# Routing one-hots: four row masks a step move from VectorE to GpSimd

## The chip, the cores and the metric

One core of a Trainium2 chip runs one program. The metric is the time of one execution on the device in microseconds (us), the median of several runs. The engines of the core are TensorE (PE in the profile, its weight loads PEld), VectorE (DVE), ScalarE (ACT), GpSimd (POOL) and SyncE (SP), which here only issues transfers. Each engine runs its own list of instructions in order; they are tied together by semaphores.

## The reference

A block of cross-attention, then a block of eight experts of which each token uses two. There are 16 batches of 256 tokens with 256 features. Cut to what matters:

```python
x = x + xattn(layernorm(x), ctx, ctx, ...)        # 120 keys per batch
h = layernorm(x)
logits = h @ Wr.T + br                            # (tokens, 8)
topk_vals, topk_idx = top_k(logits, 2)
topk_w = softmax(topk_vals)
for e in range(8):
    cw = sum(topk_w * (topk_idx == e), axis=-1)
    out += cw * (gelu(h @ W1[e].T + b1[e]) @ W2[e].T + b2[e])
z = layernorm(out + h, eps=1e-12) * ln_w + ln_b
return x + z
```

## The kernel before

The kernel has three stages. In the first it runs attention, the router and the splitting of the expert weights into a high and a low f16 part, batch by batch. In the second it runs 39 blocks of tokens through the experts: tokens are gathered by expert with indirect transfers, and results are added into a table in memory the same way. The third stage is the last layernorm. The change is in the first stage only.

The first stage is a software pipeline of steps t. In step t a batch b = t is measured (statistics of its layernorm), b = t - 1 is projected, b = t - 2 attends, b = t - 3 is measured anew for the second norm (renorm), b = t - 4 is routed (logits, top two), and b = t - 5 is published: each token gets its place in the list of its experts. Steps 8 to 15 are a hardware loop of two steps a turn; the others are written out. A publish happens in steps 5 to 20 (16 of them), a norm in steps 0 to 18. Each engine has its own function `step` that lists its work in a fixed order, and that order is what sets the order of work around the change:

- VectorE: maximum of the scores (L1060), statistics (L1074), slots (L1079, L1082), aggregates (bn_aggr, L1089, which signal `stats_ready`), the sum that gives `slots` (L1094), low part 0 of the weights (L1045, one helper for all low parts), `seat_row` and `seat_unit` (L1098, L1099: the slot number modulo 128 and divided by 128), the value bias (L1102), then four times a `hot_row` (L1107) and a `hot_unit` (L1108), then the reciprocal (L1113), the logits (L1117), low part 1 (L1045 again), the top two (L1123, L1135), the attention's sum (L1129), low part 2, the one-hots of the experts (L1141, L1148).
- GpSimd: it waits for `stats_ready` and makes the norm in four instructions (L511, L512, L514, L516; L514 is a power), which signal `rn_ready`. If the step publishes, it then makes the gates: `gap` (L530), which signals `gate_diff`; after ScalarE's exponential five more instructions (L532 to L544), the last of which writes `cw`.
- ScalarE: copies and exponentials of the attention, high part 0 of the weights (L893, one helper for all), further copies; then it waits for `gate_diff` and takes the exponential of `gap` (L937), then high part 1 (L893), the normalised rows (L899) after `rn_ready`, high part 2 and the second normalised rows. A low part on VectorE waits for its high part on ScalarE (`whi_ready`), and that for TensorE's transposes (L684).
- TensorE: among much else the router's matmuls (L765), the attention's output (L772), transposes of weights (L684), then, after `hot_ready`, four matmuls of `hot_row` by `hot_unit` (L778) that add each token's code at its place in `b_seats`, and signal `seats_mm`. The next step begins with the scores (L704).

`hot_row[i]` is 128 x 128 in f16: a row of numbers 0 to 127 compared with the partition's `seat_row`. `hot_unit[i]` is 128 x 256 in f16: 0 to 255 compared with `seat_unit`, times the token's code. Both lie in parts of `w2hi` that aren't filled yet, one set for all steps, so that they may be rewritten only when the matmuls of the step before are done. `alone` and `at_least` are waits on a semaphore; `alone` adds a counting instruction behind the wait.

Of the kernel before, what the change touches and what calls it, by code (L numbers as in the profile page):

```python
# [23 lines left out]
ALU = mybir.AluOpType  # L24
# [3 lines left out]
P = 128  # L28
# [11 lines left out]
def alone(eng, sem, n, tally):  # L40


    if not (isinstance(n, int) and n <= 0):
        eng.wait_ge(sem, n)
        eng.sem_inc(tally, 1)


def build(nc, x, ctx_in, Wq, bq, Wk, bk, Wv, bv, Wr, br, W1, b1, W2, b2, ln_w, ln_b, out):
# [5 lines left out]
    TJ = SQ // P  # L54
    NT = NB * TJ
    TOK = NB * SQ
    TOPK = 2
# [23 lines left out]
    with ExitStack() as stack:  # L81
# [3 lines left out]
        def sem(name):  # L85
            return stack.enter_context(nc.semaphore(name))
# [198 lines left out]
        rank_mm = sem("rank_mm")  # L285
        rank_kept = sem("rank_kept")
        hot_ready = sem("hot_ready")
        seats_mm = sem("seats_mm")
        seats_ready = sem("seats_ready")
        spare_ready = sem("spare_ready")  # L290
# [52 lines left out]
        SLOTTED = 5  # L343
# [134 lines left out]
        def _(pool):  # L478
# [39 lines left out]
            def step(t, u, measure, project, attend, renorm, route, publish, after, keep):  # L518
                if measure is not None or renorm is not None:
                    w = slice(0 if measure is not None else 1, 2 if renorm is not None else 1)  # L520
                    at_least(pool, xn_ready, min(t - 1, NB) if isinstance(t, int) else t - 1)
                    at_least(pool, xn2_ready, t - 4)
                    alone(pool, stats_ready, t + 1, tally_pool)
                    norm(t, mv[u][:, w, :, 0], mv[u][:, w, :, 1], nmu[u][:, w, :], ve[u][:, w, :], minus_half[:, w, :],
                         rn[u][:, w, 0, :], rn[u][:, w, 1, :], EPS_LN, rn_ready)
                if publish is not None:
                    m, p = publish
                    k = 2 * m + p
                    alone(pool, top_self, TOPS * k + TOPS, tally_pool)
                    nc.gpsimd.tensor_tensor(gap[:, :], mx[p][:, :, 1], mx[p][:, :, 0], ALU.subtract).then_inc(gate_diff, 1)  # L530
                    alone(pool, gate_exp, k + 1, tally_pool)
                    nc.gpsimd.tensor_scalar(gate_sum[:, :], gap[:, :], 1.0, None, ALU.add).then_inc(gate_self, 1)  # L532
                    alone(pool, gate_self, 4 * k + 1, tally_pool)
                    nc.gpsimd.tensor_tensor(gate2[:, :, 0], gate_sum[:, :], minus_one[:, :], ALU.pow).then_inc(gate_self, 1)
                    alone(pool, gate_self, 4 * k + 2, tally_pool)
                    nc.gpsimd.tensor_tensor(gate2[:, :, 1], gap[:, :], gate2[:, :, 0], ALU.mult).then_inc(gate_self, 1)
                    alone(pool, gate_self, 4 * k + 3, tally_pool)
                    nc.gpsimd.tensor_tensor(gate_oh[:, :, :, :].rearrange("p j k e -> p (j k) e"),
                                            oh[p][:, :, :, :].rearrange("p j k e -> p (j k) e"),
                                            gate2[:, :, :].rearrange("p j k -> p (j k)").unsqueeze(2).to_broadcast([P, TJ * TOPK, E]),  # L540
                                            ALU.mult).then_inc(gate_self, 1)
                    alone(pool, gate_self, 4 * k + 4, tally_pool)
                    at_least(pool, cw_stored[p], 16 * m)
                    nc.gpsimd.tensor_tensor(cw[p][:, :, :], gate_oh[:, :, 0, :], gate_oh[:, :, 1, :], ALU.add).then_inc(gated, 1)  # L544
# [90 lines left out]
        def _(pe):  # L635
# [58 lines left out]
            def step(t, u, measure, project, attend, renorm, route, publish, after, keep):  # L694
# [79 lines left out]
                transpose_group(t, project, 2)  # L774
                if publish is not None:
                    pe.wait_ge(hot_ready, k2 + 1)
                    for i in range(TJ * TOPK):
                        ins = nc.tensor.matmul(b_seats, hot_row[i], hot_unit[i], start=False, stop=True,  # L778
                                               skip_group_check=True)
                    ins.then_inc(seats_mm, 1)  # L780
# [241 lines left out]
        def _(dve):  # L1022
# [28 lines left out]
            def step(t, u, measure, project, attend, renorm, route, publish, after, keep):  # L1051
# [43 lines left out]
                low_part(t, project, 0)  # L1095
                if publish is not None:
                    dve.wait_ge(slot_self, SLOTTED * k + 4)
                    nc.vector.tensor_scalar(seat_row[:, :], slots[:, :], P - 1, None, ALU.bitwise_and)  # L1098
                    nc.vector.tensor_scalar(seat_unit[:, :], slots[:, :], P.bit_length() - 1, None, ALU.arith_shift_right).then_inc(slot_self, 1)  # L1099
                if project is not None:  # L1100
# [2 lines left out]
                if publish is not None:  # L1103
                    at_least(dve, seats_mm, k)
                    dve.wait_ge(slot_self, SLOTTED * k + 5)
                    for i in range(TJ * TOPK):
                        nc.vector.tensor_scalar(hot_row[i], seat_iota[:, 0:P], seat_row[:, i:i + 1], None, ALU.is_equal)  # L1107
                        ins = nc.vector.tensor_scalar(hot_unit[i], seat_iota[:, :], seat_unit[:, i:i + 1],  # L1108
                                                      codes[:, bass.ds(TJ * k + i // TOPK, 1)], ALU.is_equal, ALU.mult)
                    ins.then_inc(hot_ready, 1)  # L1110
# [228 lines left out]
```

## Time and profile before

| | us |
|---|---|
| median of 3 runs | 662.89 |
| lowest, highest | 661.45, 666.85 |
| the profiled execution | 666.81 |
| its span in the trace | 665.1 |
| VectorE busy, of the span | 447.3 (67%) |
| GpSimd busy, of the span | 321.2 (48%) |
| TensorE busy, of the span | 563.7 (85%) |

The page and the trace come from one execution. Times are counted from the start of its span. A timeline lists instructions in order of time; in brackets stands how long the engine had been idle before, and what released it ("issue": nothing that the profile shows). An "x4" merges four like instructions.

### The profile page before, as it was taken

What the parts mean: (1) busy time and instruction counts of PE and PEld (TensorE: products, weight loads), DVE (VectorE), ACT (ScalarE), POOL (GpSimd) and SP (SyncE); (2) the same over time, 40 slices, a digit from 0 to 9 for tenths busy, and PEclk for the clock granted to TensorE, in tenths of its full rate; (3) what the DMA queues carried; (4) which work ended last, traced back from release to release, by engine and by line L of the source; (5) the groups of instructions that cost most, each with busy time, mean ns of one, the idle gap of its engine ahead of it and who ended that gap; (6) DMA issues with size and microseconds to landing.
All of it is one profiled execution on the core that took longest, in us unless ns stands there. A gap on an engine that the chain in (4) does not pass through costs nothing.

```text
span 665.1 us, 18107 instructions
## 1 busy us (share of the span) xinstructions
PE 563.7 (85%) x4873; PEld 496.8 (75%) x4874; DVE 447.3 (67%) x1360; ACT 284.6 (43%) x699; POOL 321.2 (48%) x501
## 2 busy tenths in 40 slices
PE   5999888987847999999999999999999999994000
PEld 4788787876636989898989898989989898773000
DVE  2489989899774666666757575757575756552585
ACT  1687767775334333334342424343333333331342
POOL 3024433343323356565646555555555455523696
PEclk9999999899558999999999999999999999999555
DMA  7366665556323123232323232333233332322833
GB/s 215 88 195 194 188 206 175 157 170 211 97 81 121 25 51 49 48 51 45 55 41 56 43 59 40 50 48 56 40 56 43 53 41 34 54 31 23 248 133 126
DMA packets 56916, 61.49 MB, mean 92 GB/s; under 512 B 9480, under 2 KB 52432, under 8 KB 56752
## 3 DMA queue, kind: packets, MB, share of 16 engines
q1 hardware_dynamic: 38896, 37.94, 18.7%
q0 software_dynamic: 13632, 18.91, 18.4%
q10 hardware_dynamic: 4352, 4.20, 1.9%
q8 instruction: 18, 0.29, 0.2%
q14 instruction: 18, 0.15, 0.1%
HBM read 39.00 MB, written 22.02 MB: 92 GB/s over the span
## 4 chain that ended last, share of the span: by engine, by line
PE 64%; DVE 11%; POOL 7%; issue 6%; ACT 3%; DMA 2%; DVEq 1%; POOLq 0%; ACTq 0%; SPq 0%
PE bank L816 11%; PE bank L818 9%; PE bank L817 9%; PE bank L838 9%; PE bank L839 9%; PE bank L840 9%; PE bank L795 2%; POOL w1hi L623 2%; DVE st L1074 2%; PE bank L684 2%; POOL rn L514 2%; DMA sums_dram<-xn,mt 1%; POOL w1lo L616 1%; ACT w1hi L893 1%; PE bank L765 1%
## 5 line engine op out<-in xcount | busy, mean ns | idle before, releaser
L976 ACT ACTIVATE stage<-bank,mt 128x256 f32<-128x256 f32 (+1 forms) x312 | 125.0, 452 | 179.0 <-PE bank L818 152.8
L579 POOL DMA_INDIRECT sums_dram<-xn,mt x71 | 114.2, 1608 | 131.1 <-DVE xn L1236 115.5
L816 PE MATMUL bank<-xnt,w1hi 128*128 128x256 f16 (+1 forms) x624 | 164.4, 265 | 7.2 <-DVE xnt L1209 3.7
L817 PE MATMUL bank<-xnt,w1hi 128*128 128x256 f16 (+1 forms) x624 | 163.8, 264 | 0.0
L818 PE MATMUL bank<-xnt,w1lo 128*128 128x256 f16 (+1 forms) x624 | 163.7, 264 | 0.0
L838 PE MATMUL bank<-w2hi,stage 128*128 x568 | 154.9, 273 | 2.4 <-DVE xn L1236 2.2
L839 PE MATMUL bank<-w2lo,stage 128*128 x568 | 154.8, 273 | 0.0
L840 PE MATMUL bank<-w2hi,stage 128*128 x568 | 154.8, 273 | 0.0
L1218 DVE CAST stage<-stage 128x512 f16<-128x512 f32 (+1 forms) x156 | 74.1, 475 | 114.4 <-PE bank L840 113.7
L1220 DVE TENSOR_TENSOR stage<-stage 128x512 f16<-128x512 f32 (+1 forms) x156 | 102.1, 654 | 5.4
L563 POOL DMA_INDIRECT xg<-tokens_dram,mt x71 | 75.4, 1062 | 50.2 <-PE bank L795 30.9
L816 PEld LDWEIGHTS bank<-xnt,w1hi 128*128 x624 | 61.1, 98 | 20.1 <-issue 9.4
L817 PEld LDWEIGHTS bank<-xnt,w1hi 128*128 x624 | 61.3, 98 | 6.1
L818 PEld LDWEIGHTS bank<-xnt,w1lo 128*128 x624 | 61.1, 98 | 6.3
L838 PEld LDWEIGHTS bank<-w2hi,stage 128*128 128x128 f16 x568 | 55.5, 98 | 10.4 <-issue 4.5
L839 PEld LDWEIGHTS bank<-w2lo,stage 128*128 128x128 f16 x568 | 55.6, 98 | 6.4
L840 PEld LDWEIGHTS bank<-w2hi,stage 128*128 128x128 f16 x568 | 55.6, 98 | 6.3
L966 ACT CAST xnt<-bank 128x512 f16<-128x512 f32 (+1 forms) x39 | 21.4, 548 | 76.2 <-PE bank L795 76.2
L684 PE MATMUL bank<-ident,stage 128*128 128x128 f32 x256 | 45.4, 312 | 9.6 <-DVE w2lo L1045 9.0
L511 POOL TENSOR_SCALAR nmu<-mv 128x4 f32<-128x4 f32 (+1 forms) x19 | 4.6, 243 | 89.5 <-DVE mv L1089 78.9
L684 PEld LDWEIGHTS bank<-ident,stage 128*128 128x128 f32 x256 | 35.6, 162 | 13.4 <-DVE w2lo L1045 9.2
L558 POOL COPY mt<-mt 128x2 int32 (+1 forms) x39 | 34.3, 880 | 6.3 <-issue 6.3
(183 smaller groups left out, 907.8 us busy)
## 6 DMA issues: line engine op xcount, KB each, us to landing
stage<-in_L_ffn_W_dram SPq DMA_DIRECT2D x16, 768.0 KB, 5.0
x<-in_x_dram SPq DMA_DIRECT2D x16, 256.0 KB, 5.0
tokens_dram<-xn SPq DMA_DIRECT2D x16, 256.0 KB, 2.2
sums_dram<-xn SPq DMA_DIRECT2D x16, 256.0 KB, 2.7
stage<-in_L_ffn_W_dram SPq DMA_DIRECT2D x16, 256.0 KB, 3.5
w1hi<-sums_dram SPq DMA_DIRECT2D x16, 256.0 KB, 3.8
out_dram<-w1hi ACTq DMA_DIRECT2D x16, 256.0 KB, 2.4
ctx_sb<-in_ctx_dram SPq DMA_DIRECT2D x16, 120.0 KB, 4.4
```

The lines of the kernel that those rows point to most:

```text
L563: nc.gpsimd.indirect_dma_start(out=xg[p][:, t, :], out_offset=None, in_=tokens_dram, in_offset=bass.IndirectOffsetOnAxis(ap=gidx[p][:, t:t ...
L579: nc.gpsimd.indirect_dma_start(out=sums_dram, out_offset=bass.IndirectOffsetOnAxis(ap=sidx[p][:, t:t + 1], axis=0), in_=y_sb[p][:, t, :], ...
L684: ins = nc.tensor.transpose(b_w[w][:, q * P:(q + 1) * P], stage[p][:, col:col + P], ident[:, :])
L816: nc.tensor.matmul(dst, w1hi[:, col], xhi[:, k, 0:bt], start=(k == 0), stop=False)
L817: nc.tensor.matmul(dst, w1hi[:, col], xlo[:, k, 0:bt], start=False, stop=False)
L818: ins = nc.tensor.matmul(dst, w1lo[:, col], xhi[:, k, 0:bt], start=False, stop=(k == KD - 1))
L838: nc.tensor.matmul(f_y[t], hhi[:, h], w2hi[:, col], start=(c == 0), stop=False)
L839: nc.tensor.matmul(f_y[t], hhi[:, h], w2lo[:, col], start=False, stop=False)
L840: ins = nc.tensor.matmul(f_y[t], hlo[:, h], w2hi[:, col], start=False, stop=(c == KF - 1))
L976: ins = nc.scalar.activation(h32[:, c * bt:(c + 1) * bt], f_h[q][:, (c % 2) * bt:(c % 2 + 1) * bt], ACT.Gelu, bias=b1s[p][:, c:c + 1], sca ...
L1218: nc.vector.tensor_copy(hhi[:, s], h32[:, s]).then_inc(hhi_ready, 1)
L1220: nc.vector.tensor_tensor(hlo[:, s], h32[:, s], hhi[:, s], ALU.subtract).then_inc(split_ready, 1)
```

## The change

The comparison that makes the four `hot_row` tiles of a step is taken out of VectorE's loop and put on GpSimd, behind the norm and ahead of the gates. GpSimd waits there until `seat_row` and `seat_unit` are written and until the seat matmuls of the step before are done, and signals a new semaphore, `hot_row_ready`. TensorE waits for it ahead of the seat matmuls, and VectorE waits for the last step's signal before it overwrites `seat_row`. VectorE keeps the four `hot_unit` instructions. What is computed is the same.

```diff
+        hot_row_ready = sem("hot_row_ready")
...
                     norm(t, mv[u][:, w, :, 0], mv[u][:, w, :, 1], nmu[u][:, w, :], ve[u][:, w, :], minus_half[:, w, :],
                          rn[u][:, w, 0, :], rn[u][:, w, 1, :], EPS_LN, rn_ready)
+                if publish is not None:
+                    k = 2 * publish[0] + publish[1]
+                    alone(pool, slot_self, SLOTTED * k + 5, tally_pool)
+                    alone(pool, seats_mm, k, tally_pool)
+                    for i in range(TJ * TOPK):
+                        ins = nc.gpsimd.tensor_scalar(hot_row[i], seat_iota[:, 0:P], seat_row[:, i:i + 1], None, ALU.is_equal)
+                    ins.then_inc(hot_row_ready, 1)
...
                     pe.wait_ge(hot_ready, k2 + 1)
+                    pe.wait_ge(hot_row_ready, k2 + 1)
...
                     dve.wait_ge(slot_self, SLOTTED * k + 4)
+                    at_least(dve, hot_row_ready, k)
                     nc.vector.tensor_scalar(seat_row[:, :], slots[:, :], P - 1, None, ALU.bitwise_and)
...
                     for i in range(TJ * TOPK):
-                        nc.vector.tensor_scalar(hot_row[i], seat_iota[:, 0:P], seat_row[:, i:i + 1], None, ALU.is_equal)
                         ins = nc.vector.tensor_scalar(hot_unit[i], seat_iota[:, :], seat_unit[:, i:i + 1],
                                                       codes[:, bass.ds(TJ * k + i // TOPK, 1)], ALU.is_equal, ALU.mult)
```

## Rows read from the trace of the kernel before

**Rows 1.** Busy time by windows: window, its length, engines' busy us, PE clock, DMA, GB/s.
```profile
140.00:160.00 20.00, 17.46 (x147) 15.63 (x146) 19.05 (x95) 14.14 (x41) 7.09 (x21) 1.00 0.64 189
160.00:180.00 20.00, 15.20 (x92) 12.75 (x90) 17.19 (x90) 7.77 (x18) 8.74 (x28) 0.65 0.46 143
```
**Rows 2.** Timeline of one step: start us, length us, engine, line, operation, [idle before].
```profile
134.36 0.38 DVE L1089 BATCH_NORM_AGGREGATE mv<-st 128x2 f32<-128x6 f32 x4
...
135.49 0.16 DVE L1099 TENSOR_SCALAR seat_unit<-slots 128x4 int32<-128x4 int32 x1
...
135.89 0.24 DVE L1107 TENSOR_SCALAR w2hi<-seat_iota,seat_row 128x128 f16<-128x128 f16 x1
136.05 0.34 DVE L1108 TENSOR_SCALAR w2hi<-seat_iota,seat_unit,codes 128x256 f16<-128x256 f16 x1
...
136.31 0.25 DVE L1107 TENSOR_SCALAR w2hi<-seat_iota,seat_row 128x128 f16<-128x128 f16 x1
...
136.67 0.20 POOL L516 TENSOR_TENSOR rn<-nmu,rn 128x4 f32<-128x4 f32 x1
...
136.90 0.20 POOL L530 TENSOR_TENSOR gap<-mx 128x2 f32<-128x2 f32 x1
...
137.12 0.20 ACT L937 ACTIVATE gap<-gap 128x2 f32<-128x2 f32 x1 [2.05 <-POOL gap L530]
...
137.30 0.60 ACT L893 ACTIVATE w2hi<-bank 128x512 f32 x1
...
138.05 0.69 DVE L1045 SCALAR_TENSOR_TENSOR w2lo<-bank,w2hi 128x512 f32 x1 [0.26 <-ACT w2hi L893]
...
138.39 0.60 PE L778 MATMUL bank<-w2hi 128*128 128x256 f16 x4
...
143.37 0.38 DVE L1089 BATCH_NORM_AGGREGATE mv<-st 128x2 f32<-128x6 f32 x4
```
**Rows 3.** VectorE's waits from 50 to 172 us: waited for, total us, times, longest.
```profile
DVE w1lo L1045 <- ACT w1hi L893: 2.3, 8, 0.5
DVE w2lo L1045 <- ACT w2hi L893: 1.7, 6, 0.3
```
**Rows 4.** Timeline of VectorE at two places where TensorE's clock was low.
```profile
83.88 0.41 DVE L1060 TENSOR_REDUCE top<-bank 128x2 f32<-128x240 f32 x1 [0.55 <-PE bank L704]
...
120.88 0.69 DVE L1045 SCALAR_TENSOR_TENSOR w2lo<-bank,w2hi 128x512 f32 x1 [0.35 <-ACT w2hi L893]
```
**Rows 5.** Timelines and one line's durations (ns min/median/max): what GpSimd's instructions cost.
```profile
1.41 0.20 POOL L483 MEMSET upto<- 128x128 bf16 x1
1.55 0.10 POOL L484 MEMSET minus_one<- 128x2 f32 x1
...
2.20 0.28 POOL L489 TENSOR_SCALAR_AFFINE_SELECT before<-before 128x128 bf16<-128x128 bf16 x1
2.45 0.28 POOL L491 TENSOR_SCALAR_AFFINE_SELECT upto<-upto 128x128 bf16<-128x128 bf16 x1
...
620.84 0.26 POOL L613 TENSOR_SCALAR w1lo<-w1lo 128x4 f32<-128x4 f32 x1 [6.98 <-DVE w1lo L1291]
621.07 0.23 POOL L614 TENSOR_SCALAR w1lo<-w1lo 128x4 f32<-128x4 f32 x1
...
626.35 2.34 DVE L1297 TENSOR_TENSOR w1hi<-w1hi,x 128x512 f32<-128x512 f32 x2 [1.48 <-POOL w1hi L623]
627.50 0.68 POOL L613 TENSOR_SCALAR w1lo<-w1lo 128x4 f32<-128x4 f32 x1
...
L623 POOL TENSOR_TENSOR w1hi<-w1hi,ctx_sb x15: 1262/1264/1707, 625.0 to 657.9; 128x512 f32<-128x512 f32 x15
```
**Rows 6.** Timeline of the last two publish steps (t = 19 and t = 20).
```profile
172.78 0.16 DVE L1099 TENSOR_SCALAR seat_unit<-slots 128x4 int32<-128x4 int32 x1
...
175.04 0.68 DVE L1045 SCALAR_TENSOR_TENSOR w1lo<-bank,w1hi 128x512 f16<-128x512 f32 x1
...
180.92 1.04 PE L778 MATMUL bank<-w2hi 128*128 128x256 f16 x4 [1.47 <-DVE w2hi L1108]
```

## The prediction

> **What bounds the kernel now.** I read in this order: the busy time by windows, the timeline of one step, the waits of VectorE, then rows that can price the new instructions.
>
> The busy shares alone tempt one to think that the change must help. In the stage that routes tokens, roughly 50 to 190 us, VectorE is busy 19.05 of 20 us and GpSimd 7.09 of 20 [rows 1]. VectorE looks like the bound and GpSimd like the idle helper. The timeline decides whether that is so.
>
> Take the step whose norm begins with the aggregate at 134.36 us and follow who releases whom [rows 2]. VectorE's bn_aggr ends at 134.74. GpSimd then makes the norm, whose last product starts at 136.67 and ends at 136.87, and the first instruction of the gates (gap, L530) follows at 136.90. ScalarE takes the exponential of gap at 137.12, after 2.05 us of waiting for it. Only then, in ScalarE's program order, comes its high part of the weights (137.30). VectorE's low part L1045 starts at 138.05 after an idle 0.26 us, waiting for that high part. From there VectorE works nearly without a pause to the next aggregate at 143.37. The loop is VectorE, GpSimd, ScalarE, VectorE: 3.31 us from the end of the aggregate to L1045 (138.05 - 134.74) and 5.70 us from L1045 to the end of the next aggregate (143.75 - 138.05), 9.01 us in all. GpSimd is busy a third of the time, and yet its stretch from norm to gap lies wholly on the path. All that VectorE does between 134.74 and 137.79 (138.05 less the idle 0.26), the one-hots included, runs beside this stretch and is done before it.
>
> This isn't one step's accident. Between 50 and 172 us VectorE waits 14 times for a high part, 4.0 us in all [rows 3]. One of the 14 is a second low part, at 120.88 [rows 4]. The other 13 are the first low part in 13 of the 14 steps that have both a norm and a publish (t = 5 to 18); in the fourteenth the two sides tie.
>
> **The change part by part.** (a) Four instructions a step leave VectorE. Today a hot_row starts at 135.89, the hot_unit behind it at 136.05, and the next hot_row at 136.31 [rows 2]. A row thus takes 0.16 us of VectorE's time (its 0.24 us overlaps its neighbour), 0.64 us a step, 10.2 us over 16 publish steps. All of it lies in the stretch that already ends early, so I put its gain at nothing: it turns into waiting at L1045. If GpSimd and ScalarE no longer covered it, it would be worth up to those 10.2 us.
>
> (b) Four instructions a step arrive on GpSimd, between the last product of the norm and gap. Each reads 128 f16 per partition and compares them with a scalar from memory; GpSimd has no such instruction in this trace. Lower bound: affine selects of 128x128, with one input and one output, start 0.25 us apart (2.20 to 2.45) [rows 5]. Upper bound: a product with two inputs of 128x512 takes 1.264 us and a tiny one 0.20 us, so 2.08 ns an element, and 128 elements make 0.47 us [rows 2, 5]. In between, 128x4 instructions of the same operation start 0.23 us apart (620.84 to 621.07), and the memset's step from 2 to 128 elements (0.10 to 0.20 us) adds 0.10: 0.33 us [rows 5]. The new instruction is nearest to this last one in shape, but it also fetches its scalar from SBUF, and compares rather than fills. So I go most of the way to the upper bound: 0.42 us.
>
> The Trainium skill (GPSIMD Engine Reference, Engine selection) says that one-input elementwise work runs there at roughly line rate; with the 1.2 GHz of its table of specifications, 128 elements would take an estimated 0.107 us, as the memset rows bear out. With that on 0.23 us the sum below would be 4.5 us smaller.
>
> What is queued behind the four counts, not their busy time. On GpSimd it is gap. For gap waits ScalarE's exponential, and behind that stand ScalarE's high part, both normalisations and its second high part. For the high part waits VectorE's L1045, and behind it stands the rest of the step up to the next aggregate. Nothing in this chain has room. The path grows by 4 x 0.42 = 1.68 us and, for the two added waits, some 0.05 us (today GpSimd gets past the wait ahead of gap in 0.03 us, 136.87 to 136.90) [rows 2]. That is 1.73 us in each of 14 steps, 24.2 us.
>
> (c) The waits themselves. GpSimd's wait for the seat units is covered: they end at 135.65, the norm at 136.87 [rows 2]. Its wait for the last step's seat matmuls, and VectorE's for the last step's hot rows, point a whole step back. TensorE's new wait stands ahead of the seat matmuls, at 138.39 today [rows 2]; rows that are ready by 138.6 hold it 0.2 us. Behind it TensorE has scores and transposes for the next step; what VectorE and ScalarE need of them is itself needed 1.7 us later. I price it at nothing.
>
> (d) What comes off. Two steps of before were held partly by TensorE at its lower clock: VectorE waited 0.55 us at 83.88 and 0.35 us at 120.88 [rows 4]. A longer GpSimd stretch swallows these waits: minus 0.9 us.
>
> (e) The last two publish steps have no norm. In t = 19 gap did not depend on the slots; now it stands behind rows that need seat_unit, ready at 172.94 [rows 6]. With rows until 174.7, exponential until 175.1 and high part until 175.7, the low part goes from 175.04 [rows 6] to about 175.8, of which perhaps 0.2 us is left at the step's end. In t = 20 the seat matmuls at 180.92 had waited 1.47 us for VectorE's one-hots [rows 6]; shorter VectorE work lets them start perhaps 0.2 us sooner. Together nothing.
>
> Sum: 24.2 - 0.9 = +23.3 us, all before 190 us; the expert stage and the last norm keep their lengths. The profiled execution took 666.8 us (span 665.1), 3.9 above the median of 662.9 and at the upper end of the three runs. The sum is a difference inside it, so I add it to the median: 686 us. With 0.25 us an instruction (1.05 us a step) it is 14.7 - 0.9 = +13.8, 677 us; with 0.47 us (1.93 a step) 27.0 - 0.9 = +26.1, 689 us.
>
> **The rivals.**
> A. VectorE's own stretch sets the step, and the change is faster. Place: the 3.05 us from 134.74 to 137.79. For it: VectorE is busy 95% in the window, and 0.26 us of waiting could be the mere flight of a signal. It decides if the way over gap has 1.73 us of room in each step. Against it: ScalarE, in order, sat idle 2.05 us before gap and began the high part 0.18 us later, and its high part ended (137.90) 0.15 us ahead of L1045 [rows 2]: no room. It would give 662.9 - 10.2, 653 us.
> B. The rows cost no more than memsets of 128 elements, a start every 0.14 us (1.41 to 1.55) [rows 5]: 0.61 us a step, 8.5 - 0.9 = +7.6, 670 us, close to no difference. Nothing that reads is so cheap here.
> C. The rows are far dearer. While VectorE ran two products with two inputs in SBUF (from 626.35, 2.34 us), GpSimd's 128x4 instruction at 627.50 took 0.68 us in place of 0.26 [rows 5]. At 0.68 us each it is 2.77 us a step, 38.8 - 0.9 = +37.9, 701 us. Against it: by 136.9 VectorE is at its last units and then reads PSUM; and today the product at 136.67 and gap take their usual 0.20 us beside hot_units [rows 2].
> The Trainium skill (SBUF — State Buffer, Who interferes with whom) says that a VectorE instruction with two SBUF inputs, or one in a 2-port mode, shuts GpSimd out for its whole length. The 0.68 us agrees for two inputs; the 0.20 us beside hot_units shows no such cost for these.
> D. TensorE's clock. With steps of 10.7 us TensorE idles more. From 160 to 180 us, busy 15.2 of 20, it was granted 0.65, against 1.00 from 140 to 160 [rows 1]: 1.2 GHz for most of the time. At 1.2 GHz the seat matmuls take 1.04 us in place of 0.60 [rows 2, 6]. The low stretches of before cost 0.35 to 0.55 us each [rows 4]; if ten more of the steps caught one at 0.5 us, that adds 5 us: 691 us.
>
> **How the numbers follow.** The forecast (the rows on the path at 0.25 to 0.5 us each): 0.68. D: 0.12. C: 0.10. B: 0.06. A: 0.04. The range leaves out A, B and the dearer half of C, and holds the rest: 676 to 698. About 1% (6.6 us) is what a measurement of this kernel can tell from no change. Slower by over 1%: the forecast, C, D and a small part of B, 0.92. Within 1%: the rest of B, 0.05. Faster by over 1%: most of A, 0.03.
>
> **What would show it.** Right: gap starts 3.9 us after the aggregate's end in place of 2.16; ScalarE's idle before L937 goes from 2.05 to 3.8 us; VectorE's idle before its first L1045 goes from 0.26 to about 2.6 us (0.26 + 0.64 + 1.73), some 35 us in the stage in place of 4; norms start 10.7 us apart; the expert stage keeps its length. Wrong: norms still start 9 us apart (A); rows closer than 0.2 us (B) or spaced over 0.6 us (C); TensorE rather than ScalarE ends VectorE's waits (D).

## The result and the profile after

| | before | after |
|---|---|---|
| median, us | 664.43 (4 runs) | 699.28 (4 runs) |
| lowest, highest | 661.45, 666.85 | 697.6, 701.42 |
| the profiled execution | 666.81 | 699.05 |
| its span in the trace | 665.1 | 697.2 |
| VectorE busy | 447.3 | 437.6 |
| GpSimd busy | 321.2 | 364.1 |

The kernel before was timed once more here, beside the kernel after, and its median of four is 664.43 us. The medians differ by 34.9 us (a ratio of 1.0525); the ratio estimated from the single runs is 1.0543, with a 95% interval of 1.051 to 1.0576. Predicted were +23.3 us, 686 us. The measured time lies 1.3 us above the range (676 to 698).

First the windows of the kernel after, with the columns of [rows 1].

```profile
140.00:160.00 20.00, 15.55 (x111) 12.77 (x109) 12.59 (x60) 10.35 (x28) 11.45 (x27) 0.91 0.46 143
160.00:180.00 20.00, 16.89 (x114) 14.98 (x114) 13.46 (x66) 10.93 (x31) 9.79 (x23) 0.83 0.47 146
```

In the stage that routes tokens VectorE is busy 12.59 us of 20 where it was busy 19.05 [rows 1]. The engine that looked like the bound has lost a third of its share, and the kernel is slower. GpSimd went from 7.09 to 11.45.

One step says why. This is the timeline of the kernel after, over the step whose aggregate starts at 152.28 us, with the columns of [rows 2].

```profile
152.28 0.38 DVE L1098 BATCH_NORM_AGGREGATE mv<-st 128x2 f32<-128x6 f32 x4
...
153.41 0.17 DVE L1109 TENSOR_SCALAR seat_unit<-slots 128x4 int32<-128x4 int32 x1
...
153.81 1.11 DVE L1117 TENSOR_SCALAR w2hi<-seat_iota,seat_unit,codes 128x256 f16<-128x256 f16 x4
...
154.59 0.20 POOL L517 TENSOR_TENSOR rn<-nmu,rn 128x4 f32<-128x4 f32 x1
...
154.95 2.36 POOL L532 TENSOR_SCALAR w2hi<-seat_iota,seat_row 128x128 f16<-128x128 f16 x4 [0.16 <-issue]
...
157.27 0.20 POOL L538 TENSOR_TENSOR gap<-mx 128x2 f32<-128x2 f32 x1
...
157.46 0.60 PE L787 MATMUL bank<-w2hi 128*128 128x256 f16 x4 [0.98 <-POOL w2hi L532]
157.50 0.20 ACT L946 ACTIVATE gap<-gap 128x2 f32<-128x2 f32 x1 [4.50 <-POOL gap L538]
157.68 0.60 ACT L902 ACTIVATE w2hi<-bank 128x512 f32 x1
...
158.43 0.69 DVE L1054 SCALAR_TENSOR_TENSOR w2lo<-bank,w2hi 128x512 f32 x1 [3.15 <-ACT w2hi L902]
```

The last product of the norm starts at 154.59 and gap at 157.27: 2.68 us, where it was 0.23 (136.67 to 136.90) [rows 2]. Each step has 2.45 us more between the two. The four rows fill 2.32 us of it (154.95 to 157.27), 0.58 us each. ScalarE waits 4.50 us ahead of gap's exponential, where it waited 2.05. VectorE waits 3.15 us ahead of the low part, where it waited 0.26 [rows 2]. New is a wait of TensorE of 0.98 us ahead of the seat matmuls.

The waits of VectorE from 50 to 190 us of the kernel after:

```profile
DVE w1lo L1054 <- ACT w1hi L902: 18.5, 6, 3.1
DVE w2lo L1054 <- ACT w2hi L902: 18.4, 6, 3.2
```

Together 36.9 us in 12 waits, one in each of the steps t = 5 to 16, where [rows 3] has 4.0 us in 14 waits over t = 5 to 18. The waits of t = 17 and t = 18, behind this window, are 2.3 and 2.8 us: 42.0 us for the same 14 steps. And the price of one row, as min, median and max of its 64 instances in the kernel after:

```profile
L532 POOL TENSOR_SCALAR w2hi<-seat_iota,seat_row x64: 595/602/646, 50.2 to 212.9; 128x128 f16<-128x128 f16 x64
```

**Where the 34.9 us are.** I take three marks: the norm of t = 5, the norm of t = 18, and the first matmul of the expert stage. After:

```profile
48.28 0.24 POOL L512 TENSOR_SCALAR nmu<-mv 128x4 f32<-128x4 f32 x1 [6.44 <-DVE mv L1098]
...
195.42 0.24 POOL L512 TENSOR_SCALAR nmu<-mv 128x2 f32<-128x2 f32 x1 [2.52 <-DVE mv L1098]
...
235.08 0.28 PE L825 MATMUL bank<-xnt,w1hi 128*128 128x256 f16 x1 [1.92 <-DVE xnt L1218]
```

and before:

```profile
50.44 0.24 POOL L511 TENSOR_SCALAR nmu<-mv 128x4 f32<-128x4 f32 x1 [6.43 <-DVE mv L1089]
...
166.83 0.24 POOL L511 TENSOR_SCALAR nmu<-mv 128x2 f32<-128x2 f32 x1 [2.15 <-DVE mv L1089]
...
202.55 0.28 PE L816 MATMUL bank<-xnt,w1hi 128*128 128x256 f16 x1 [1.96 <-DVE xnt L1209]
```

Between the first two lie 13 periods of the pipeline: 116.4 us before, 147.1 after, +30.7 or 2.37 us a period. Between the last two lie the end of t = 18 and the two publish steps that have no norm: 35.7 us before, 39.7 after, +3.9. What follows is 462.6 before (665.1 - 202.55) and 462.1 after. The start is 2.2 us earlier in this execution of after; it varies from 46.7 to 50.4 us over the kernels of the table below, with no order that follows the edits.

These two stretches are what the experiments are read by. In the table, "median" is the kernel's median less that of the kernel before in the same comparison.

| kernel | 13 periods, us | tail, us | sum less before | median less before |
|---|---|---|---|---|
| before | 116.4 | 35.7 | | |
| after | 147.1 | 39.7 | +34.7 | +34.9 |
| kept_and_added | 147.7 | 40.3 | +35.9 | +34.1 |
| two_rows | 133.6 | 36.7 | +18.2 | +17.4 |
| gap_before_rows | 122.7 | 40.8 | +11.4 | +10.2 |
| after_gap_early | 120.0 | 39.7 | +7.6 | +9.3 |
| gap_early_seats_late | 112.5 | 39.7 | +0.1 | +1.5 |
| tail_on_vector | 147.0 | 35.8 | +30.8 | +29.6 |
| before_gap_early | 114.2 | 35.7 | -2.2 | -1.8 |
| before_gap_early_seats_late | 114.2 | 35.8 | -2.2 | -3.8 |
| combined_tail_on_vector | 113.2 | 35.7 | -3.3 | -4.7 |

The two last columns agree within 1.9 us everywhere, so the effect of each edit is in these stretches to within 2 us. Each trace is one execution; where two kernels of the table are compared with each other, the columns can differ by up to 3 us (gap_early_seats_late and before_gap_early_seats_late: 2.3 us apart in the traces, 5.3 in the medians).

### The profile page after: what moved, and what is told of

Same layout as the page of the kernel before. It is cut to its first block, busy times and chain, and to the rows that moved or that the text cites. A ratio compares the mean times of both kernels' runs of the same rounds, so it can differ in the third digit from the quotient of the medians.

```text
span 697.2 us, 18177 instructions
## 1 busy us (share of the span) xinstructions
PE 572.9 (82%) x4873; PEld 499.1 (72%) x4874; DVE 437.6 (63%) x1296; ACT 284.3 (41%) x699; POOL 364.1 (52%) x565
## 4 chain that ended last, share of the span: by engine, by line
PE 59%; POOL 12%; DVE 10%; issue 8%; ACT 3%; DMA 2%; DVEq 1%; POOLq 0%; ACTq 0%; SPq 0%
PE bank L825 10%; PE bank L827 9%; PE bank L826 9%; PE bank L847 9%; PE bank L848 9%; PE bank L849 9%; POOL w2hi L532 4%; PE bank L804 2%; POOL w1hi L631 2%; DVE st L1083 2%; POOL rn L515 2%; DMA sums_dram<-xn,mt 1%; POOL w1lo L624 1%; PE bank L692 1%; ACT w1hi L902 1%
## 5 line engine op out<-in xcount | busy, mean ns | idle before, releaser
L571 POOL DMA_INDIRECT xg<-tokens_dram,mt x71 | 79.0, 1113 | 49.8 <-PE bank L804 30.5
L692 PE MATMUL bank<-ident,stage 128*128 128x128 f32 x256 | 47.8, 323 | 9.7 <-DVE w2lo L1054 9.0
L692 PEld LDWEIGHTS bank<-ident,stage 128*128 128x128 f32 x256 | 37.1, 168 | 15.1 <-DVE w2lo L1054 10.2
L1054 DVE SCALAR_TENSOR_TENSOR w1lo<-bank,w1hi 128x512 f16<-128x512 f32 (+1 forms) x32 | 21.9, 686 | 36.2 <-ACT w1hi L902 36.2
```

Of the source, the lines that this page charges most:

```text
L571: nc.gpsimd.indirect_dma_start(out=xg[p][:, t, :], out_offset=None, in_=tokens_dram, in_offset=bass.IndirectOffsetOnAxis(ap=gidx[p][:, t:t ...
L692: ins = nc.tensor.transpose(b_w[w][:, q * P:(q + 1) * P], stage[p][:, col:col + P], ident[:, :])
```

## The experiments

**1. Is the work taken from VectorE worth anything?** VectorE makes the four rows as before; GpSimd makes four more into a spare place, so that it has the new work and VectorE loses none.

```diff
-                        ins = nc.gpsimd.tensor_scalar(hot_row[i], seat_iota[:, 0:P], seat_row[:, i:i + 1], None, ALU.is_equal)
+                        ins = nc.gpsimd.tensor_scalar(spare_row[:, i * P:(i + 1) * P], seat_iota[:, 0:P], seat_row[:, i:i + 1], None, ALU.is_equal)
...
+                        nc.vector.tensor_scalar(hot_row[i], seat_iota[:, 0:P], seat_row[:, i:i + 1], None, ALU.is_equal)
                         ins = nc.vector.tensor_scalar(hot_unit[i], ...)
```

> VectorE keeps its four hot_rows, and GpSimd makes four rows of the same form at the same place into a tile that nothing reads, with the same waits. Theory 1 (the added GpSimd time is on the path, the removed VectorE time is worth nothing): the time of the changed kernel, 697 to 702 us, and VectorE's idle ahead of its first low part 0.64 us shorter than the 3.15 us there. Theory 2 (the removed VectorE work did give time back, and the rows cost more than the net shows): up to 10 us more than the changed kernel, 705 to 710. Theory 3 (the rows are slow because VectorE's f16 one-hots hold a port): rows that now run beside more of these take longer than 2.36 us for four.

Measured: 699.78 us (698.88 to 702.02), ratio 1.0521 (1.0483 to 1.0559). That is the time of the changed kernel. VectorE's waits for a high part in its trace:

```profile
DVE w1lo L1055 <- ACT w1hi L903: 15.8, 6, 2.7
DVE w2lo L1055 <- ACT w2hi L903: 15.7, 6, 2.7
```

They are 31.5 us where the kernel after has 36.9: each of the 12 is shorter by 0.45 us, most of the 0.64 us of the rows put back, and the periods stay nearly as long (147.7 us for 13; ten of them are 0.06 to 0.14 us longer). So the removal of VectorE's rows buys 0.1 us a step at most, and the loss is GpSimd's.

Here VectorE's rows and GpSimd's run at the same time for a moment, which tests contention:

```profile
155.76 0.25 DVE L1118 TENSOR_SCALAR w2hi<-seat_iota,seat_row 128x128 f16<-128x128 f16 x1
155.93 0.34 DVE L1119 TENSOR_SCALAR w2hi<-seat_iota,seat_unit,codes 128x256 f16<-128x256 f16 x1
156.07 2.43 POOL L533 TENSOR_SCALAR w2hi<-seat_iota,seat_row 128x128 f16<-128x128 f16 x4 [0.16 <-issue]
156.18 0.37 DVE L1118 TENSOR_SCALAR w2hi<-seat_iota,seat_row 128x128 f16<-128x128 f16 x1
156.47 0.38 DVE L1119 TENSOR_SCALAR w2hi<-seat_iota,seat_unit,codes 128x256 f16<-128x256 f16 x1
```

GpSimd's four take 2.43 us in place of 2.36. VectorE's row takes 0.37 in place of 0.25 and its unit 0.38 in place of 0.34. The engines disturb one another by a tenth of a microsecond or two a step. They overlap for 0.8 us only; that the 0.58 us a row doesn't come from such an overlap is shown by experiment 4.

**2. Does the place matter, or the amount?** GpSimd does the same work, but gap goes ahead of the four rows.

```diff
+                if publish is not None:
+                    alone(pool, top_self, TOPS * k + TOPS, tally_pool)
+                    nc.gpsimd.tensor_tensor(gap[:, :], mx[p][:, :, 1], mx[p][:, :, 0], ALU.subtract).then_inc(gate_diff, 1)
                 if publish is not None:
                     k = 2 * publish[0] + publish[1]
                     alone(pool, slot_self, SLOTTED * k + 5, tally_pool)
...
-                    alone(pool, top_self, TOPS * k + TOPS, tally_pool)
-                    nc.gpsimd.tensor_tensor(gap[:, :], mx[p][:, :, 1], mx[p][:, :, 0], ALU.subtract).then_inc(gate_diff, 1)
```

> The changed kernel with gap moved ahead of the four rows, still behind the norm. Theory 1 (what costs is that ScalarE's in-order list waits for gap): the loop over ScalarE has its old length, and what remains is TensorE held at the seat matmuls, rows ready 2.6 us after the norm, some 1.2 us later than it came there before, of which 0 to 1 us a step reaches VectorE: 663 to 680 us. Rival (what costs is TensorE's new wait, or GpSimd's time as such): no change from the changed kernel, 697 to 702 us.

Measured: 675.89 us (675.61 to 677.15), ratio 1.0163 (1.0131 to 1.0194). Some 25 of the 35 us are gone (ratio 1.0543 to 1.0163) with not one instruction fewer. The rest has another owner. From this kernel's trace:

```profile
129.26 0.60 PE L790 MATMUL bank<-w2hi 128*128 128x256 f16 x4 [1.13 <-POOL w2hi L537]
129.98 1.12 PE L715 MATMUL bank<-work,xnt 128*128 128x120 f32 x8
...
131.14 0.41 DVE L1072 TENSOR_REDUCE top<-bank 128x2 f32<-128x240 f32 x1 [0.69 <-PE bank L715]
```

TensorE stands before the seat matmuls until the rows are there, the scores behind them come late, and VectorE's maximum of the scores waits for these (5.8 us in 12 waits from 50 to 190 us). In the changed kernel this second chain lies hidden behind the first. Here the first has its old length again (VectorE, rid of its rows, still waits 0.65 us for the high part ahead of its low part at 127.59), and the late scores come on top: 0.48 us a wait, and a period of 9.44 us where before has 8.95.

**3. Half the amount.** Rows 0 and 1 stay on GpSimd, rows 2 and 3 go back to VectorE.

```diff
-                    for i in range(TJ * TOPK):
+                    for i in range(2):
                         ins = nc.gpsimd.tensor_scalar(hot_row[i], seat_iota[:, 0:P], seat_row[:, i:i + 1], None, ALU.is_equal)
...
+                        if i >= 2:
+                            nc.vector.tensor_scalar(hot_row[i], seat_iota[:, 0:P], seat_row[:, i:i + 1], None, ALU.is_equal)
```

> Rows 0 and 1 on GpSimd, rows 2 and 3 stay on VectorE. Theory 1 (0.58 us a row in each of 14 steps, plus 0.12 us for the waits): 14 x (1.17 + 0.12) - 0.9 = +17 us, 680 to 683 us. Rival (a fixed cost of the handover, such as the waits, dominates): nearly as slow as four rows, over 690 us.

Measured: 683.02 us (680.83 to 684.34), ratio 1.0265 (1.0225 to 1.0305): half of the loss for half of the rows. One step of its trace:

```profile
133.83 0.27 POOL L517 TENSOR_TENSOR rn<-nmu,rn 128x4 f32<-128x4 f32 x1
...
134.18 1.36 POOL L532 TENSOR_SCALAR w2hi<-seat_iota,seat_row 128x128 f16<-128x128 f16 x2
...
135.51 0.19 POOL L538 TENSOR_TENSOR gap<-mx 128x2 f32<-128x2 f32 x1
...
135.73 0.20 ACT L946 ACTIVATE gap<-gap 128x2 f32<-128x2 f32 x1 [3.25 <-POOL gap L538]
```

The way from the product to gap is 1.68 us, 1.45 more than before, and a period is 1.33 us longer (133.6 - 116.4, over 13). With all four rows these were 2.45 and 2.37. So a period grows by nearly all that is put on this stretch, at two sizes.

**4. What a row costs by itself.** To the kernel before, nine groups of four GpSimd instructions are added at its start, ahead of its first norm. Their results are not used.

```diff
+            for i in range(4):
+                ins = nc.gpsimd.tensor_scalar(pr16[i][:, 0:P], seat_iota[:, 0:P], codes[:, i:i + 1], None, ALU.is_equal)
...
+            for i in range(4):
+                ins = nc.gpsimd.tensor_scalar(pr16[i][:, 0:64], seat_iota[:, 0:64], codes[:, i:i + 1], None, ALU.is_equal)
...
+            for i in range(4):
+                ins = nc.gpsimd.tensor_scalar(pr16[i][:, 0:P], seat_iota[:, 0:P], 5.0, None, ALU.mult)
...
+            for i in range(4):
+                ins = nc.gpsimd.tensor_copy(pr16[i][:, 0:P], seat_iota[:, 0:P])
```

> The kernel before, with nine groups of four GpSimd instructions at the start of the program, before VectorE has much to do; their results are not used. Theory A (0.58 us is the price of the form itself): four comparisons of 128 f16 with a scalar from memory are again 0.58 us apart with VectorE idle. Theory B (the price came from VectorE's f16 one-hots holding a port): 0.33 us apart. What makes up the price: if the fetch of the scalar, the same comparison with a constant is 0.33 to 0.4 us apart and the group of four elements is as dear as 0.45; if the element rate, 64, 128 and 256 elements lie on a line of 2 to 3 ns an element; if the comparison, a product with a constant is cheaper than a comparison with one; if the f16 type, the f32 comparison is cheaper.

Measured: one execution of 677.33 us. It is longer than the kernel before, since GpSimd's norms stand behind the new instructions; only the rows matter. GpSimd's timeline:

```profile
3.76 2.36 POOL L505 TENSOR_SCALAR w2hi<-seat_iota,codes 128x128 f16<-128x128 f16 x4
6.21 1.67 POOL L509 TENSOR_SCALAR w2hi<-seat_iota,codes 128x64 f16<-128x64 f16 x4
7.97 3.61 POOL L513 TENSOR_SCALAR w2hi<-seat_iota,codes 128x256 f16<-128x256 f16 x4
11.67 2.30 POOL L517 TENSOR_SCALAR w2hi<-seat_iota 128x128 f16<-128x128 f16 x4
14.05 2.33 POOL L521 TENSOR_SCALAR w2hi<-seat_iota 128x128 f16<-128x128 f16 x4
16.48 2.34 POOL L525 TENSOR_SCALAR w2hi<-ones,iota 128x128 f32<-128x128 f32 x4
18.91 2.31 POOL L529 TENSOR_SCALAR w2hi<-ones 128x128 f32<-128x128 f32 x4
21.28 1.00 POOL L533 COPY w2hi<-seat_iota 128x128 f16<-128x128 f16 x4
22.38 1.11 POOL L537 TENSOR_SCALAR w2hi<-ones,iota 128x4 f32<-128x4 f32 x4
```

In order: the comparison with a scalar from memory at 128, 64 and 256 elements a partition, f16; comparison and product with a constant; the f32 comparison with a scalar from memory; the f32 product with a constant; a plain copy; and the f32 comparison at 4 elements. A quarter of each: 0.28 us for 4 elements, 0.42 for 64, 0.59 for 128, 0.90 for 256. That is about 0.27 us and then 2.4 to 2.7 ns an element ((0.90 - 0.59) / 128 and (0.59 - 0.42) / 64). Comparison or product, constant or memory, f16 or f32: 2.30 to 2.36 us for four. Only the copy differs, with 0.25 us. VectorE was busy 3.57 us of the 21 in this stretch, and the groups that ran while it was nearly idle (from 14 us on, 0.15 us busy of 9.5) cost the same. So the price is the instruction's own.

**5 and 6. Gap ahead of the norm.** gap doesn't depend on the norm. In the kernel before and in the kernel after it is put ahead of it, and taken out of its old place.

```diff
+                if publish is not None:
+                    m, p = publish
+                    k = 2 * m + p
+                    alone(pool, top_self, TOPS * k + TOPS, tally_pool)
+                    nc.gpsimd.tensor_tensor(gap[:, :], mx[p][:, :, 1], mx[p][:, :, 0], ALU.subtract).then_inc(gate_diff, 1)
                     norm(t, mv[u][:, w, :, 0], mv[u][:, w, :, 1], ...)
```

> The kernel before, with gap moved ahead of the norm on GpSimd; the one-hots stay on VectorE. Theory (the step is bound by VectorE, norm, gap, ScalarE's high part, with 0.26 us of VectorE's idle in it): ScalarE's high part no longer waits for the norm, VectorE's idle ahead of the first low part goes, and VectorE alone sets the step: 14 x 0.26 = 3 to 4 us less than before, ratio 0.994 to 0.996. If instead the 0.26 us was the mere flight of a signal, no change.

> The changed kernel with gap moved ahead of the norm. Theory: no wait of ScalarE stands behind the rows any more; VectorE has 0.64 + 0.26 us less a step; but rows are ready only 4.65 us after the aggregate's end, and TensorE, held at the seat matmuls, brings the next scores 6.3 us after it, where VectorE would take them at 5.2 us. So steps of 9.2 to 9.5 us, bound by GpSimd and TensorE: 666 to 675 us. If TensorE's hold doesn't matter: 653 to 658 us.

Measured: before_gap_early 661.43 us (658.68 to 663.61), ratio 0.9966 (0.9948 to 0.9984); after_gap_early 672.45 us (670.97 to 674.08), ratio 1.0137 (1.0112 to 1.0161). The first gains 1.8 us (2.2 in the trace) where 3 to 4 were expected; the waits for a high part are down to 1.0 us from 50 to 161 us, but a period is only 0.17 us shorter, and what took the rest isn't shown. With both gaps moved, the price of the four rows on GpSimd is 11.0 us (672.45 - 661.43) and not 34.9. In the trace of after_gap_early:

```profile
129.74 0.60 PE L790 MATMUL bank<-w2hi 128*128 128x256 f16 x4 [0.89 <-POOL w2hi L537]
...
131.62 0.41 DVE L1072 TENSOR_REDUCE top<-bank 128x2 f32<-128x240 f32 x1 [0.81 <-PE bank L715]
```

It is the second chain again (7.9 us in 12 waits for the scores).

**7 and 8. The seat matmuls one place later.** On top of 5 and 6, TensorE makes a step's seat matmuls behind the scores and the first group of transposes of the next step. The last publishes (t = 16 to 20) keep their place. `seats` holds the waits and the four matmuls; the diff is that of the kernel with rows on GpSimd.

```diff
                 transpose_group(t, project, 0)
+                if after is not None and not (isinstance(t, int) and t > NB):
+                    seats(2 * after[0] + after[1])
...
-                if publish is not None:
-                    pe.wait_ge(hot_ready, k2 + 1)
-                    pe.wait_ge(hot_row_ready, k2 + 1)
-                    for i in range(TJ * TOPK):
-                        ins = nc.tensor.matmul(b_seats, hot_row[i], hot_unit[i], start=False, stop=True,
-                                               skip_group_check=True)
-                    ins.then_inc(seats_mm, 1)
+                if publish is not None and isinstance(t, int) and t >= NB:
+                    seats(k2)
```

> As after_gap_early, and TensorE makes the seat matmuls of steps 5 to 15 one step later, behind the next step's scores and first transposes, so that it doesn't stand waiting for GpSimd's rows. Theory: now the VectorE time that was taken off is on the path: 0.64 + 0.26 us less in each of 11 to 14 steps, 654 to 659 us. Rival (TensorE or GpSimd, busy over 80% of the shorter step, becomes the bound, or TensorE's clock falls): 660 us or more.

> The kernel before, with both moves (gap ahead of the norm, seat matmuls one step later) and the one-hots on VectorE. It tells what of the last kernel's time is due to the rows on GpSimd. Theory: VectorE's full list sets the step, so as before_gap_early, 3 to 4 us less than before, and 7 to 9 us slower than the same with the rows on GpSimd.

Measured: gap_early_seats_late 664.68 us (663.33 to 666.07), ratio 1.002 (1.0005 to 1.0035); before_gap_early_seats_late 659.38 us (658.84 to 663.43), ratio 0.9959 (0.9942 to 0.9975). The hold of TensorE is thus the second cause: with it gone, a period of the kernel with rows on GpSimd is 8.65 us (112.5 / 13), 0.58 less than in after_gap_early and 0.30 less than before.

In before_gap_early_seats_late the same move leaves the periods as they were (114.2 us for 13), since TensorE isn't held there.

But I had expected more: 654 to 659 us, and 7 to 9 us less than with the rows on VectorE. It is 5.3 us more than that. A period is only 0.13 us shorter (8.65 against 8.78) for 0.64 us of rows. Two things are left. The first is in the loop, in the trace of gap_early_seats_late:

```profile
127.70 0.42 DVE L1120 TENSOR_TENSOR work<-bank,bv_bc 120x256 f32<-120x256 f32 x1
...
128.03 1.11 DVE L1125 TENSOR_SCALAR w2hi<-seat_iota,seat_unit,codes 128x256 f16<-128x256 f16 x4
128.26 1.03 PE L786 MATMUL bank<-wrt,work 128*128 128x8 f32 x8 [1.01 <-DVE work L1120]
...
129.15 1.11 PE L793 MATMUL bank<-work 120*128 120x256 f32 x4
129.33 0.17 DVE L1134 TENSOR_TENSOR lg<-bank,br_bc 128x16 f32<-128x16 f32 x1
```

VectorE is through with the units at 129.14, but the logits start at 129.33: the router's matmuls were themselves released by VectorE's value bias, end at 129.29, and the attention's output comes behind. This chain doesn't get shorter when VectorE has four rows fewer, so only a part of the 0.64 us comes back. That is read from one step of the trace; no run tests it. The second is the tail, which kept its 39.7 us.

**9. The tail alone.** In the changed kernel, the last three publishes (t = 18 to 20) make their rows on VectorE again. The loop is that of the changed kernel.

```diff
+        LAST_ROWS = 18
...
-                if publish is not None:
+                if publish is not None and not (isinstance(t, int) and t >= LAST_ROWS):
                     k = 2 * publish[0] + publish[1]
                     alone(pool, slot_self, SLOTTED * k + 5, tally_pool)
...
+                        if isinstance(t, int) and t >= LAST_ROWS:
+                            nc.vector.tensor_scalar(hot_row[i], seat_iota[:, 0:P], seat_row[:, i:i + 1], None, ALU.is_equal)
```

> The changed kernel, but in the last three publish steps (t = 18, 19, 20) VectorE makes the four rows as before. Theory: from the norm of t = 18 to the first expert matmul the changed kernel took 39.7 us and the kernel before 35.7, because TensorE's seat matmuls, transposes, ScalarE's high part 3 and VectorE's low part 3 follow on the rows there; with VectorE's rows this is 35.7 again: 4 us less than the changed kernel, 695 to 696 us. If the 4 us came from something carried over from the longer steps: no change, 699 us.

Measured: 693.13 us (691.23 to 696.41), ratio 1.043 (1.0392 to 1.0468). The tail goes from 39.7 to 35.8 us, the 13 periods stay at 147.0. The medians differ by more than these 3.8 us, by some 5 to 6, and the time is 2 to 3 us below what was expected; that excess is within the width of the two intervals. What the tail looked like with rows on GpSimd, from the trace of the kernel after:

```profile
199.63 1.01 PE L787 MATMUL bank<-w2hi 128*128 128x256 f16 x4 [2.25 <-POOL w2hi L532]
...
206.62 1.01 PE L787 MATMUL bank<-w2hi 128*128 128x256 f16 x4 [0.85 <-POOL w2hi L532]
...
213.61 1.01 PE L787 MATMUL bank<-w2hi 128*128 128x256 f16 x4 [2.35 <-POOL w2hi L532]
```

Counted from the norm of t = 18 (195.42) the three stand at 4.2, 11.2 and 18.2 us; in the kernel before they stood at 2.0, 8.0 and 14.1 (the last is the one at 180.92 in [rows 6]). They slip by 2.2, 3.2 and 4.1.

**10. All three together.** Gap ahead of the norm, the seat matmuls late, the last three publishes on VectorE; the rows of the other 13 publishes stay on GpSimd. The edits are those of 6, 7 and 9.

> gap ahead of the norm, seat matmuls one step later, rows on GpSimd in steps 5 to 17 and on VectorE in the last three. Theory: 4 us less than the same without the last edit (664.7), 660 to 661 us, so no more than level with the kernel before with gap early and the rows on VectorE (661.4) or that with late seats (659.4), because from the 0.64 us a step that VectorE is rid of only what lies ahead of TensorE's router matmuls comes back. If the rows off VectorE are worth their full 0.64 us: 655 us.

Measured: 658.85 us (657.36 to 659.45), ratio 0.9917 (0.9889 to 0.9945). It is 0.8% faster than the kernel before, with an interval clear of 1, and 5.8% below the changed kernel, and 1 to 2 us below what was expected. Its waits for a high part from 50 to 190 us, a window that here takes in the last two publish steps, are 6.9 us:

```profile
DVE w1lo L1064 <- ACT w1hi L912: 5.0, 5, 2.0
...
DVE w2lo L1064 <- ACT w2hi L912: 1.9, 4, 1.2
```

Of these, 2.4 us lie ahead of 160 us, in the steps t = 5 to 17, for which the changed kernel has 39.2.

Against before_gap_early_seats_late (0.9959, 0.9942 to 0.9975), the same with all rows on VectorE, the intervals just touch and the traces differ by 1.0 us in the 13 periods (113.2 and 114.2). Whether the move of the rows, in its best surroundings, gains anything of its own is not settled; if so it is about 1 us in the loop, where it costs 30.7 in its first place.

## Why the prediction was right and where it was wrong

**The path: right, and shown.** The loop VectorE, GpSimd, ScalarE, VectorE sets the step, and whatever is put between norm and gap lengthens it. Gap starts 4.61 us after the aggregate's end (157.27 - 152.66), where 3.9 was forecast and 2.16 stood; ScalarE's wait went from 2.05 to 4.50 (forecast 3.8), VectorE's from 0.26 to 3.15 (forecast 2.6). The norms are 11.3 us apart on average, where 10.7 was forecast. VectorE's sum is 42.0 us over the 14 steps where some 35 was forecast. All of them came, and all larger, mainly by one cause: the price in (b). Two_rows shows the loss in proportion, gap_before_rows takes most of it away by the order alone.

**Step (a), removal worth nothing: right.** Kept_and_added has the same time with VectorE's rows back, and periods that are longer by some 0.1 us, about what GpSimd's rows lose beside them. Rival A falls with it: VectorE busy 95% of a window was not VectorE as the bound.

**Step (b), the price of a row: wrong, and most of the miss.** The prediction took 0.42 us and set 0.47 as the upper bound. Measured are 0.58 us between starts. The bound came from a product with two inputs, at 2.08 ns an element; to take it as a bound is to hold that an instruction with one input can't be dearer per element. Experiment 4 shows that it is: 2.4 to 2.7 ns an element on 0.27 us. The rows that the prediction leant on from below were affine selects and fills, other instructions with other rates; a plain copy too costs 0.25 us. The difference is 4 x 0.16 = 0.64 us a step, 9.0 us over 14 steps. The Trainium skill (GPSIMD Engine Reference, Engine selection) has elementwise work with one input at roughly line rate; the measured 0.58 us stands against the 0.107 us estimated from it, and the measurement decides.

The same step took 0.05 us for the two waits. The 2.45 us less four rows of 0.58 leave 0.12: 1.0 us over 14 steps.

**Step (d), the waits swallowed: borne out, but its sum fits by luck.** 13 x 2.45 - 0.9 = 30.95 us, and the 13 periods grew by 30.7. Taken one by one, from norm to norm, they show more. Ten grew by 2.24 to 2.47 us, 2.37 on average. The two that hold the waits of [rows 4] (t = 8 and t = 12) grew by 1.81 and 1.70 only, together 1.4 less than twice the path's 2.45, where (d) has 0.9. And one, t = 15, grew by 3.53, which is rival D. These are 0.8 us too little, 1.4 too little and 1.1 too much against 13 x 2.45, and their sum happens to be near (d).

**Step (c), the waits: right in the loop, by cover alone.** TensorE is held 0.98 us at the seat matmuls, where 0.2 us was forecast with the cheaper rows. It costs nothing in the changed kernel, since VectorE is late by more. Experiments 2 and 5 to 8 show what it costs with that cover gone: about 0.6 us a period (9.23 against 8.65).

**Step (e), the last two publish steps at nothing: wrong.** The tail grew by 3.9 us. Its step t = 18 has a norm and belongs to (b), with 2.45 us; the rest, about 1.5 us by this subtraction (1.9 by the slips of the seat matmuls), is (e). The step reckoned with the low part and with VectorE's shorter work, but took the rows at 1.76 us, not 2.36, and gave TensorE 0.2 us back where it lost time: the seat matmuls slip by 1.0 us more in t = 19 and by 0.9 more in t = 20. Tail_on_vector shows that the whole 3.9 us come from these three steps' rows.

Together: 9.0 + 1.0 + 1.5 = 11.5 us, and 34.9 less 23.3 is 11.6. The match is closer than the account deserves: it stands on the sum in (d) and on medians of kernels whose executions spread by 4 to 5 us.

**The rivals.** B (fills) is far off. C came nearest in time (701 us), in part by luck: its 0.68 us a row is 0.10 too dear, and (e) is missing from it. Its cause is wrong: it took GpSimd to be slowed by VectorE. The rows cost 0.59 us with VectorE nearly idle (experiment 4), 0.58 in every step of the changed kernel, and 0.61 where VectorE's rows overlap them (2.43 / 4). In experiment 1 the overlap costs 0.07 us in four rows on GpSimd and 0.12 and 0.04 us on VectorE. The Trainium skill (SBUF — State Buffer, Who interferes with whom) has the engine that issues second blocked for the other's whole instruction, but only if VectorE's has two SBUF inputs or runs in a 2-port mode. No such blocking is seen for these f16 instructions with one input; in which mode they run no run here shows.

D, TensorE's lower clock, cost time in one step. These are, with the columns of [rows 1], the windows of t = 15, from its norm to the next one, in the kernel before, in the kernel after and in tail_on_vector, whose instructions in this step are those of the kernel after; then a wait of VectorE in the kernel after.

```profile
143.94:152.09 8.15, 7.12 (x59) 6.48 (x58) 7.77 (x38) 5.78 (x17) 3.54 (x11) 1.00 0.64 197
...
164.32:176.00 11.68, 9.92 (x57) 8.70 (x56) 7.34 (x34) 5.97 (x17) 5.83 (x15) 0.71 0.59 190
...
166.92:177.50 10.58, 8.64 (x70) 7.29 (x69) 7.19 (x34) 6.50 (x19) 5.83 (x14) 1.00 0.63 199
...
175.08 0.17 DVE L1088 TENSOR_TENSOR slot_e<-bank,slot 128x16 f32<-128x16 f32 x1 [0.99 <-PE bank L744]
```

The granted clock is 0.71 in the kernel after and 1.00 in the other two, and the step takes 1.1 us more than in tail_on_vector. VectorE waits 0.99 us in it for a matmul. So D was worth 1.1 us in this execution, where 5 us for ten steps was priced. In t = 17 the clock was low too (0.68 from 185.93 to 195.42 us), and the period grew by the ordinary 2.37. How often it strikes in the other executions isn't shown.

**What stays open.** Why an ordinary period grows by 2.37 us when the path grows by 2.45 isn't shown. The 0.16 us between the norm's last product and the first row has no releaser in the profile. Why an element costs 2.5 ns in these instructions isn't shown either, only that it does.

## What to carry to other kernels

An engine that is busy a third of the time can still be wholly on the path: before work is moved to a helper, follow the loop through the helper's queue and put the new work behind whatever another engine waits for, not ahead of it. Here the same four instructions cost 35 us in one place and 10 when the one 0.20 us instruction that ScalarE waits for goes ahead of them. And an instruction whose kind isn't in the trace has no upper bound from another kind: price it by itself, at two sizes, before a sum is built on it.

## What the runs showed of the hardware

GpSimd's tensor_scalar costs 0.28 us for 4 elements a partition, 0.42 for 64, 0.59 for 128 and 0.90 for 256, the same within 3% for comparison and product, constant and scalar from memory, f16 and f32. That is more per element than its product of two tensors (1.264 us for 512 [rows 5]), and more than twice its own copy (0.25 us for 128). VectorE makes the same row in 0.25 us, and in 0.16 us of its time when neighbours overlap [rows 2].
